# Output projection of the shared layer: from one fp32 pass to three products of split operands, done in two halves of the hidden rows

## The edit

- The output projection's operands are split. Hidden chunks are kept as HIDHIGH and HIDLOW (fp32r), the output weights as SHAREDHIGH and SHAREDLOW; each of the 8 fp32 products of a tile becomes three fp32r products. The bias product stays fp32.
- It is done in two halves: part 0 (chunks 0 to 3 and the bias product) between chunks 3 and 4, part 1 (chunks 4 to 7) at the end. Each part adds its ten tiles to X, so there are 20 adds instead of 10. The output weights come as two loads of half the size.
- Chunk 4 waits for all ten adds of part 0. From chunk 4 on, spans rotate over three pairs of PSUM banks instead of two.
- ScalarE makes a high copy of every late span (and of chunks 0 and 1 and the weights), VectorE the low part; the late branch product goes through the SILU tile in place.
- ScalarE and VectorE split the input weights of chunk 3 ahead of the first half of the output weights.
- The 20 adds of gathered expert rows come 5 each after chunks 4 to 7 (before: 4 each after chunks 3 to 7).

```diff
--- before.py
+++ after.py
@@ -1550,9 +1550,10 @@
         _, WHIGH0, WLOW0, WHIGH1, WLOW1, SHIGH, SLOW, SLOTS, OUT = shared_memory(
             nc, gap("gap1", NT * D), *((n, [128, HC, D], F32R) for n in ("WHIGH0", "WLOW0", "WHIGH1", "WLOW1")),
             ("SHIGH", [128, HC, 128], F32R), ("SLOW", [128, HC, 128], F32R), ("SLOTS2", [128, 2, D], F32), ("OUT2", [128, 2, D], F32))
-        _, HIDLATE, WSHARED, _, RES = shared_memory(
-            nc, gap("gap2", NT * D), ("HIDLATE", [128, HC - 2, N], F32), ("WSHARED", [128, HC, D], F32), gap("gap3", 16384 - (HC - 2) * N - HC * D),
-            ("RES2", [TP, BACK, D], F32))
+        HP = HC // 2
+        _, HIDHIGH, HIDLOW, WSHARED, SHAREDHIGH, SHAREDLOW, _, RES = shared_memory(
+            nc, gap("gap2", NT * D), ("HIDHIGH", [128, HP, N], F32R), ("HIDLOW", [128, HP, N], F32R), ("WSHARED", [128, HP, D], F32),
+            ("SHAREDHIGH", [128, HP, D], F32R), ("SHAREDLOW", [128, HP, D], F32R), gap("gap3", 16384 - 2 * HP * N - 3 * HP * D), ("RES2", [TP, BACK, D], F32))
         sb("first_to_last", [128, NT * D + 16384 + RING * H2 + 2 * 2 * DC * 128], F32)
         HIDN = MID[0:TP, :, :]
         WIN, WINLOW, WHIGH, WLOW = [WIN0, WIN1], [WINLOW0, WINLOW1], [WHIGH0, WHIGH1], [WLOW0, WLOW1]
@@ -1560,7 +1561,6 @@
         WRAW = sb("WRAW", [128, HC, D], F32)
         WINHIGH = [sb(f"WINHIGH{p}", [128, 2, DC, 128], F32R) for p in range(2)]
         HIDFIRST = sb("HIDFIRST", [128, 2, N], F32)
-        HID = lambda j, c0, w: HIDFIRST[:, j, c0:c0 + w] if j < 2 else HIDLATE[:, j - 2, c0:c0 + w]
         SILU = [sb(f"SILU{p}", [128, 512], F32) for p in range(2)]
         XN = sb("XN2", [TP, ROWS, D], F32)
         EB = sb("EB", [R2 + 1, D], F32)
@@ -1589,6 +1589,7 @@
         ex_mm, ex_silu, ex_done = sem("ex_mm"), sem("ex_silu"), sem("ex_done")
         sent = [sem(f"f_sent{i}") for i in range(RING)]
         x_high, x_low, win_high, win_low = sem("x_high"), sem("x_low"), sem("win_high"), sem("win_low")
+        shared_high, shared_low, first_high, first_low, late_high, late_low = sem("shared_high"), sem("shared_low"), sem("first_high"), sem("first_low"), sem("late_high"), sem("late_low")
         in_mm, silu_done, hid_done, shared_mm, shared_added = sem("in_mm"), sem("silu_done"), sem("f_hid_done"), sem("shared_mm"), sem("shared_added")
         slots_in = [sem(f"f_slots_in{q}") for q in range(2)]
         slots_turned = [sem(f"f_slots_turned{q}") for q in range(2)]
@@ -1599,6 +1600,9 @@
         half = lambda h: slice(HC // 2 * h, HC // 2 * (h + 1))
         winv = d["in_w"].rearrange("w (c p) (s j q) -> w j p s c q", p=128, s=2, q=128)
         woutv = d["out_w"].rearrange("e (j p) f -> e p j f", p=128)
+
+        def place(m):
+            return (ER + m) % 3 if m < 6 else 1 + m % 2 if m < 3 * HP else m % 3
 
         def end(engine, e):
 
@@ -1641,12 +1645,15 @@
                     sp.wait_ge(y_copied, g + 3)
                     sp.wait_ge(out_stored, 16 * g + 32)
                     sp.dma_start(rows_out[bass.ds(128 * g, 128), :], OUT[:, bass.ds(g % 2, 1), :].rearrange("p o c -> p (o c)")).then_inc(out_stored, 16)
-                sp.dma_start(WSHARED[:, :, :], woutv[0]).then_inc(shared_in, 16)
+                sp.dma_start(WSHARED[:, :, :], woutv[0][:, 0:HP, :]).then_inc(shared_in, 16)
                 for j in range(4, HC):
                     sp.wait_ge(in_mm, 6 * (j - 1))
                     load_win(j)
+                    if j == HP:
+                        sp.wait_ge(shared_low, 1)
+                        sp.dma_start(WSHARED[:, :, :], woutv[0][:, HP:HC, :]).then_inc(shared_in, 16)
                 for t in range(NT):
-                    sp.wait_ge(shared_added, t + 1)
+                    sp.wait_ge(shared_added, NT + t + 1)
                     sp.dma_start(d["out"][t * TP:(t + 1) * TP, :], k.X[:, t, :]).then_inc(stored, 16)
                 sp.wait_ge(stored, 16 * NT)
 
@@ -1841,10 +1848,10 @@
 
                     for i, (c0, w) in enumerate(SPANS):
                         m = 3 * j + i
-                        b = (ER + m) % 3 if j < 2 else 1 + m % 2
+                        b = place(m)
                         dve.wait_ge(silu_done, m + 1)
                         dve.wait_ge(in_mm, 2 * m + 2)
-                        nc.vector.tensor_tensor(HID(j, c0, w), SILU[m % 2][:, 0:w], bank[2 * b + 1][:, 0:w], ALU.mult).then_inc(hid_done, 1)
+                        nc.vector.tensor_tensor(HIDFIRST[:, j, c0:c0 + w], SILU[m % 2][:, 0:w], bank[2 * b + 1][:, 0:w], ALU.mult).then_inc(hid_done, 1)
 
                 for m in range(5, ER):
                     expert_rows(m)
@@ -1878,18 +1885,50 @@
                     nc.vector.scalar_tensor_tensor(out=k.X[:, t, :], in0=RES[:, n % BACK, :], scalar=D2.WEIGHT[:, r, t:t + 1],
                                                    in1=k.X[:, t, :], op0=ALU.mult, op1=ALU.add).then_inc(back_added, 1)
 
+                def split_first(j):
+
+                    dve.wait_ge(first_high, j + 1)
+                    nc.vector.tensor_tensor(HIDLOW[:, j, :], HIDFIRST[:, j, :], HIDHIGH[:, j, :], ALU.subtract).then_inc(first_low, 1)
+
+                def split_weights(part):
+
+                    dve.wait_ge(shared_high, part + 1)
+                    nc.vector.tensor_tensor(SHAREDLOW[:, :, :], WSHARED[:, :, :], SHAREDHIGH[:, :, :], ALU.subtract).then_inc(shared_low, 1)
+
+                def late_rows(j):
+
+                    for i, (c0, w) in enumerate(SPANS):
+                        m = 3 * j + i
+                        dve.wait_ge(silu_done, m + 1)
+                        dve.wait_ge(in_mm, 2 * m + 2)
+                        nc.vector.tensor_tensor(SILU[m % 2][:, 0:w], SILU[m % 2][:, 0:w], bank[2 * place(m) + 1][:, 0:w], ALU.mult).then_inc(hid_done, 1)
+                        dve.wait_ge(late_high, m - 5)
+                        nc.vector.tensor_tensor(HIDLOW[:, j % HP, c0:c0 + w], SILU[m % 2][:, 0:w], HIDHIGH[:, j % HP, c0:c0 + w],
+                                                ALU.subtract).then_inc(late_low, 1)
+
+                def add_shared(part):
+
+                    for t in range(NT):
+                        dve.wait_ge(shared_mm, NT * part + t + 1)
+                        nc.vector.tensor_tensor(k.X[:, t, :], k.X[:, t, :], bank[2 + t % 4][0:TP, :], ALU.add).then_inc(shared_added, 1)
+
                 chunk_low(2)
+                for j in range(2):
+                    split_first(j)
                 for j in range(2, HC):
                     if j + 1 < HC:
                         chunk_low(j + 1)
-                    shared_rows(j)
-                    for n in range(4 * (j - 3), 4 * (j - 2)):
-                        if n >= 0:
+                    late_rows(j)
+                    if j in (2, HP):
+                        split_weights(j // HP)
+                    if j == HP - 1:
+                        add_shared(0)
+                        dve.wait_ge(shared_added, NT)
+                    if j >= HP:
+                        for n in range(NT * TOP2 * (j - HP) // HP, NT * TOP2 * (j - HP + 1) // HP):
                             add_back(n)
                 dve.wait_ge(back_added, NT * TOP2)
-                for t in range(NT):
-                    dve.wait_ge(shared_mm, t + 1)
-                    nc.vector.tensor_tensor(k.X[:, t, :], k.X[:, t, :], bank[2 + t % 4][0:TP, :], ALU.add).then_inc(shared_added, 1)
+                add_shared(1)
 
             @block.scalar
             def _(act):
@@ -1968,15 +2007,41 @@
                     act.wait_ge(y_mm, g + 1)
                     nc.scalar.activation(OUT[:, bass.ds(g % 2, 1), :], Y[:, bass.ds(g % 2, 1), :], ACT.Copy).then_inc(y_copied, 1)
 
+                def late_rows(j):
+
+                    for i, (c0, w) in enumerate(SPANS):
+                        m = 3 * j + i
+                        act.wait_ge(in_mm, 2 * m + 1)
+                        if m < 8:
+                            act.wait_ge(hid_done, m - 1)
+                        else:
+                            act.wait_ge(late_low, m - 7)
+                        nc.scalar.activation(SILU[m % 2][:, 0:w], bank[2 * place(m)][:, 0:w], ACT.Silu).then_inc(silu_done, 1)
+                        act.wait_ge(hid_done, m + 1)
+                        nc.scalar.activation(HIDHIGH[:, j % HP, c0:c0 + w], SILU[m % 2][:, 0:w], ACT.Copy).then_inc(late_high, 1)
+
+                def split_weights(part):
+
+                    act.wait_ge(shared_in, 16 * (part + 1))
+                    if part:
+                        act.wait_ge(shared_mm, NT)
+                    nc.scalar.activation(SHAREDHIGH[:, :, :], WSHARED[:, :, :], ACT.Copy).then_inc(shared_high, 1)
+
                 chunk_high(2)
+                act.wait_ge(hid_done, 6)
+                for j in range(2):
+                    nc.scalar.activation(HIDHIGH[:, j, :], HIDFIRST[:, j, :], ACT.Copy).then_inc(first_high, 1)
                 for j in range(2, HC):
                     if j + 1 < HC:
                         chunk_high(j + 1)
```

(58 more changed lines are left out.)

## The computation

```python
flat = layernorm(x) * ln_scale + ln_bias                # 1250 x 512
h_shared = swiglu(flat @ shared_in_w.T)                 # 1250 x 1024, silu(a) * b
out_shared = h_shared @ shared_out_w.T + shared_out_b   # 1250 x 512
...                                                     # gates: 2 of 8 experts for each row
h_expert = swiglu(flat @ expert_in_w.T)
routed = cnt @ expert_out_bias
for e in range(8):
    routed = routed + comb[:, e:e+1] * (h_expert @ expert_out_weight[e].T)
x = x + out_shared + routed
```

## The kernel as it stood

| | value |
|---|---|
| median of three runs | 1648.8 us |
| the profiled execution: its own time | 1652.42 us |
| its span | 1650.7 us |
| busy share: TensorE (PE) | 89% |
| TensorE weight loads (PEld) | 67% |
| VectorE (DVE) | 45% |
| ScalarE (ACT) | 39% |
| GpSimd (POOL) | 21% |
| granted TensorE clock, mean | 0.931 of full |
| last expert tile ends, chunk 2 begins on TensorE | about 1474 us, 1477.67 us |
| chunks 2 to 7 on the chain | 85.12 us |
| first matmul of the output projection | 1564.68 us |
| last matmul of the projection ends | 1645.60 us |

### Its profile

The page is one execution under the profiler, slowest core; times in us unless marked ns, Lnnn a source line. Parts: engine busy times, 40 slices in busy tenths (PEclk is TensorE's granted clock), DMA queues, the critical chain, the costliest instruction groups (busy, mean ns, idle before and its releaser), DMA issues. The chain is left out here.

```text
span 1650.7 us, 23005 instructions
## 1 busy us (share of the span) xinstructions
PE 1462.0 (89%) x7448; PEld 1103.9 (67%) x7449; DVE 736.8 (45%) x1438; ACT 644.4 (39%) x1118; POOL 353.2 (21%) x339
## 2 busy tenths in 40 slices
PE   5988799769999955799999899996999999989998
PEld 3565455555666634678778778775787788768833
DVE  6978540256000145566765765668541222223300
ACT  0123222414555531576775775764311222221100
POOL 0000000004322364211111111110022546653200
PEclk9999799756999985799999999998899999999999
DMA  3000695033666662042343433460243556654211
GB/s 93 0 0 0 268 409 214 25 108 103 211 204 219 202 203 82 19 67 42 57 70 45 57 57 40 55 153 1 78 99 101 169 193 205 203 182 110 62 31 31
DMA packets 114375, 184.39 MB, mean 112 GB/s; under 512 B 23264, under 2 KB 45792, under 8 KB 114305
## 3 DMA queue, kind: packets, MB, share of 16 engines
q0 software_dynamic: 39952, 72.72, 20.1%
q1 hardware_dynamic: 74333, 110.73, 19.3%
q10 hardware_dynamic: 20, 0.00, 0.0%
HBM read 95.01 MB, written 70.41 MB: 100 GB/s over the span
## 5 line engine op out<-in xcount | busy, mean ns | idle before, releaser
L1223 POOL DMA_DIRECT2D X<-OUTS x70 | 59.3, 848 | 366.7 <-ACT OUTS L1374 301.6
L1287 DVE TENSOR_TENSOR PTL<-turn,PTH 125x1000 fp32r<-125x1000 f32 (+1 forms) x160 | 121.8, 803 | 34.7 <-ACT PTH L1387 34.2
L275 PE MATMUL pA<-hot_src,hot_dst 125*125 125x500 bf16 (+1 forms) x576 | 114.9, 359 | 22.2 <-DVE hot_src L232 22.2
L1266 DVE CUSTOM_DVE_ANT_0 PROB<-score,NM 125x1250 f32<-125x1250 f32 x80 | 116.4, 1455 | 17.2 <-PE score L1469 17.1
L1387 ACT ACTIVATE PTH<-turn 125x1000 fp32r<-125x1000 f32 (+1 forms) x160 | 102.0, 690 | 52.5 <-PE turn L1504 52.2
L1092 PEld LDWEIGHTS mbank<-SLOTST,W 128*128 128x128 f32 x752 | 93.0, 197 | 42.9 <-issue 41.8
L984 DVE SCALAR_TENSOR_TENSOR X<-RES,m_WEIGHT,X 125x512 f32<-125x512 f32 x40 | 30.0, 751 | 200.2 <-DMA RES<-m_rows_out,m_INDEX 199.8
L275 PEld LDWEIGHTS pA<-hot_src,hot_dst 125*125 125x125 bf16 x576 | 74.5, 143 | 60.8 <-DVE hot_src L232 32.2
L1504 PE MATMUL turn<-IDENT,PROB 125*125 125x125 f32 x800 | 106.5, 282 | 9.7 <-DVE PTL L1287 9.0
L1366 ACT ACTIVATE PROB<-PROB,TOP 125x1250 f32<-125x1250 f32 x80 | 107.2, 1340 | 15.5 <-DVE TOP L1266 14.8
L1504 PEld LDWEIGHTS turn<-IDENT,PROB 125*125 125x125 f32 x800 | 99.0, 195 | 18.1 <-issue 17.6
(11 more groups left out here) (375 smaller groups left out, 2897.8 us busy)
## 6 DMA issues: line engine op xcount, KB each, us to landing
X<-OUTS POOLq DMA_DIRECT2D x70, 250.0 KB, 4.0
W<-w SPq DMA_DIRECT2D x32, 512.0 KB, 4.5
WRAW<-out_w POOLq DMA_DIRECT2D x16, 1024.0 KB, 7.0
f_rows_in<-BLANK SPq DMA_DIRECT2D x2, 7424.0 KB, 50.9
m_rows_out<-BLANK SPq DMA_DIRECT2D x1, 14080.0 KB, 38.0
SLOTS<-f_rows_in SPq DMA_DIRECT2D x50, 256.0 KB, 2.7
m_rows_out<-OUT SPq DMA_DIRECT2D x47, 256.0 KB, 3.4
f_rows_out<-BLANK SPq DMA_DIRECT2D x1, 6912.0 KB, 44.7
```

Source lines behind the costliest of these rows:

```text
L275: last = nc.tensor.matmul(blocks5(out), hot_dst[:, s * TP:(s + 1) * TP], five(hot_src[:, s * N + c0:s * N + c0 + w]), start=opening and s ...
L1266: nc.vector.tensor_tensor_reduce(out=five(PROB[u % 3][:, :]), in0=blocks5(score[0:TP, 0:1280]), in1=five(k.NM[:, u % NT, :]), scale=1.0, s ...
L1287: nc.vector.tensor_tensor(pt_tiles(PTL, u, t0, n), turn_tiles(t0, n), pt_tiles(k.PTH, u, t0, n), ALU.subtract).then_inc(prob_low, 1)
```

## A guess before measuring

TensorE was taken to bound the end: ten projection tiles fall from 81.1 to 65.9 us, 15.2 us less; with about 0.8 us of wait added and some 0.6 us gone, net about 15 us, giving 1634 us, range 1630.5 to 1639.

## Measured

Change in run time: -0.77%.

The changed kernel takes 1636.48 us (median of six runs, 1634.48 to 1638.12) against 1648.43 us for the kernel before (median of six, 1646.22 to 1652.59). The ratio is 0.9923, 95% interval 0.9908 to 0.9938, which is 10.2 to 15.2 us less. The profiled execution has a span of 1636.0 us, before 1650.7 us.

A forecast was written before the change was run, and what follows sets the result against it.

The forecast's parts named there:

- about 15 us: Whole kernel: net gain, from 15.2 us removed, about 0.8 us of new wait and some 0.6 us of old wait gone.
- the one named: Output projection: TensorE sets the end, and replacing a tile's eight fp32 products by 24 split ones removes 15.2 us.
- wait between the halves: Start of chunk 4: waits for the first half's last add, 0.69 us, and its signals, about 0.8 us.
- wait of 0.65 us for the last hidden span: Ahead of the old projection: its wait for the last hidden span, some 0.6 us, goes.
- The price of a split product: Projection tiles: twelve split products take 2.77 us, as twelve fp32r products of 512 columns do in the expert loop.
- the forecast of 65.9 us: Output projection: ten tiles at 3.82 us in the first half and 2.77 us in the second.
- 15.2 us were forecast to go: Output projection: ten tiles fall from 81.1 us to 65.9 us.
- The splits: Chunks: splits bring VectorE to some 8.6 us and ScalarE to some 5 us in 14 us, without holding TensorE.
- The stores: Stores now follow each other three times as fast; up to 3 us left for them and stalls at the seams.
- The slow side: Split products at the lower clock throughout: 55 us more than forecast, ending at 1689 us; chance of slower 0.015.

## Afterwards

### Why the prediction was right, and where it was off

**The main cause.** The forecast was 1634 us, between 1630.5 and 1639; measured are 1636.48 us. That is 11.95 us less than the kernel before by the medians, where about 15 us were forecast. The cause is the one named: the output projection is bound by TensorE, and three fp32r products are cheaper than one fp32 product. Eight fp32 products of a tile took 7.06 us, its 24 split ones take 2.98 + 2.80 us. With the products alone put back to fp32, and halves, splits, banks and adds left as changed, the kernel took 1650.75 us (ratio to the kernel before 1.0006, interval 0.9985 to 1.0028), and TensorE's time from the first to the last product grew by 12.80 us. From chunk 2 to the last matmul that kernel took 168.32 us in its trace, the kernel before 167.93 us. So that step accounts for the whole gain and the new arrangement for none of it.

**What the path gained and lost.** In the two traces the projection's products went from 80.92 us to 40.11 + 28.04 = 68.15 us, 12.77 us less. The new wait between the halves costs 0.86 us, and a wait of 0.65 us for the last hidden span ahead of the projection is gone. The transposes are 0.15 us shorter. That is 12.7 us. The stretch from chunk 2 to the last matmul shrank by 13.40 us; the other 0.7 us lie in the products of chunks 2 to 7 (85.12 us before, 29.27 + 55.17 = 84.44 us now). They are luck and not the change: over the six traces taken with the change chunks 2 and 3 took 29.08 to 30.27 us, as the granted clock came back sooner or later. The chain of the kernel before:

```profile
1477.67 85.12 PE fbank L2052 x432
1562.80 0.03 issue
...
1563.45 1.01 PE fbank L2093 x8
...
1564.68 6.87 PE fbank L2099 x16
1571.55 1.05 PE fbank L2102 x2
1572.60 7.06 PE fbank L2099 x16
```

**The price of a split product was right, the tile of the first half was not.** The forecast took 2.77 us for twelve split products, from an expert loop whose products all go over 128 rows, and 1.05 us for the bias product, from the old projection: 3.82 us a tile. Measured are 4.03 us, from the second tile on. The product of 9 rows costs its neighbours something: it starts 0.32 us after the product ahead of it, and the first product after it and the one after that are 0.33 us apart, elsewhere 0.23 us. TensorE's timeline of the changed kernel (L2172 is the bias product, two instructions):

```profile
1517.18 0.39 PE L2167 MATMUL fbank<-SHAREDHIGH,HIDLOW 128*125 128x512 f32 x1
1517.50 1.12 PE L2172 MATMUL fbank<-EB,WRAW 9*125 9x512 f32 x2
1518.55 0.50 PE L2167 MATMUL fbank<-SHAREDHIGH,HIDHIGH 128*125 128x512 f32 x1
1518.88 0.40 PE L2167 MATMUL fbank<-SHAREDLOW,HIDHIGH 128*125 128x512 f32 x1
```

The trace before had shown it, as 7.06 us for eight products in tiles that follow a bias product, against 6.87 us in the first tile. The sum read the 7.06 us as the price of the products and left the same 0.19 us out on the new side. That is 9 x 0.19 = 1.7 us of the 2.2 us by which ten tiles missed the forecast of 65.9 us; the other 0.5 us are 2.79 and 2.80 instead of 2.77 us for twelve products. A further 0.2 us were on the old side: ten tiles at 8.11 us are 81.1 us, and the trace has 80.92 us, as the first tile was shorter. Together these are why 15.2 us were forecast to go and 12.77 us went.

**Why a bias product costs so much.** My first reading, weight loads around an fp32 product that stay exposed, fell: with the bias products in fp32r the gaps stayed and a tile took 3.40 us, where thirteen products at 0.233 us are 3.03 us. With the bias product in fp32 but over 128 rows, zeros below the ninth, a tile took 0.86 + 2.78 = 3.64 us and the projection lost 3.71 us. So the gaps go with a product over 9 operand rows among products over 128, 0.37 us a tile (3.71 us in ten tiles). The Trainium skill, page "TensorEngine Tiling (Array Packing)", section "Key Properties", says that a change of tiling mode drains TensorE. Idle gaps on both sides of the product would fit that, but no trace shows whether 9 rows mean another mode, and no run tells a drain apart from another cause tied to the row count. Why the 9 rows cost this stays open.

**The wait between the halves was sized right.** Forecast was 0.8 us, measured 0.86 us. With that wait moved one span later, to where the banks are in fact the same, the stretch from the first split product to the last was 0.91 us shorter.

**The splits cost nothing, as forecast.** The forecast gave VectorE some 8.6 us of work in 14 us and ScalarE some 5 us. From 1574 to 1588 us they had 8.72 and 4.42 us. The stretch ahead of it, 1560 to 1574 us, had 9.92 and 5.54 us (VectorE 10.33 us if one reads 1562 to 1576 us), since it holds the split of the second half of the output weights as well, one subtract of 2.29 us on VectorE, which the forecast's sum left out. It held nothing up: TensorE has no idle time within the chunks. With a second subtract and a second copy for every span of chunks 3 to 7, TensorE's time from the first split product to the last was 124.19 us, where it is 124.18 us without. The stores, which follow each other faster now, cost nothing that the trace shows either: 5.1 us lie between the last matmul and the end in both traces.

**The slow side did not come.** The forecast's way to slower was that split products run at the lower clock. The granted clock was 1.00 over both halves, the higher of the two levels (2.4 GHz).

**What the median leaves open.** The ratio's interval allows 10.2 to 15.2 us. The stage's own gain by the trace, 12.7 us without the chance part, lies within; the forecast of 15 us does too, at its edge. Medians alone would not have shown the missing 2 us. The traces did, since the scatter lies ahead of the stage: chunk 2 began between 1466.96 and 1477.67 us in the seven traces, and no edit changes the work of the expert loop before it.

### What to carry to other kernels

Where TensorE is busy without a gap and a product is plain fp32, three fp32r products of split operands are worth it as soon as other engines have room for the splits: 5.8 us instead of 7.06 us for eight products of 512 columns here, with VectorE busy about 10 of 14 us at most. Price a stage from a tile that has the same neighbours as the new one, and look at whether the first tile of the old stage differs from the later ones: that difference is a cost of the neighbourhood, and it stays when the rest shrinks. A product over few rows in the middle of full ones can be cheaper padded with zeros: here a tile took 3.64 us with the 9 rows padded to 128 and 4.03 us without.

### What the runs showed of the hardware that was not expected

- An fp32 product over 9 rows and 512 columns costs 1.05 us and delays the products behind it by 0.19 us; the same product over 128 rows costs 0.86 us and delays nothing. The timeline of weight loads shows the difference. First the changed kernel, then the kernel with 128 rows (start us, us, engine, line, operation, idle time ahead of it):

```profile
1516.94 0.18 PEld L2167 LDWEIGHTS fbank<-SHAREDHIGH,HIDLOW 128*125 128x125 f32 x1
1517.50 0.29 PEld L2172 LDWEIGHTS fbank<-EB,WRAW 9*125 9x125 f32 x2 [0.37 <-issue]
1518.54 0.18 PEld L2167 LDWEIGHTS fbank<-SHAREDHIGH,HIDHIGH 128*125 128x125 f32 x1 [0.76 <-issue]
```

```profile
1512.05 0.18 PEld L2169 LDWEIGHTS fbank<-SHAREDHIGH,HIDLOW 128*125 128x125 f32 x1
1512.29 0.42 PEld L2174 LDWEIGHTS fbank<-EB,WRAW 128*125 128x125 f32 x2
1512.95 0.19 PEld L2169 LDWEIGHTS fbank<-SHAREDHIGH,HIDHIGH 128*125 128x125 f32 x1 [0.24 <-issue]
```

With 9 rows the load waits until 1517.50 us, when the product itself starts; with 128 rows it starts 0.24 us after the load ahead of it, while an earlier product runs. The load of 9 rows isn't shorter than one of 128: 0.180 against 0.186 us on average. The Trainium skill, page "TensorE: Matmul & The Clock Gate", section "LDWEIGHTS (loading the stationary operand)", says that the time goes with the columns and not with the rows, and the trace agrees as to the rows. The same page, section "The mechanism", says in its list that a load overlaps products in flight only when it goes to another group of rows, and just ahead of the list it also allows a load into a background weight buffer. Here loads over all 128 rows start while an earlier product over all 128 rows runs, so the "only" does not hold; whether a background buffer is at work no trace shows.

- Two chunks of the same 144 products took 29.08 to 30.27 us from trace to trace, by when the granted clock came back; the four chunks behind them took 55.13 to 55.19 us. TensorE had stood for 3.41 us ahead of them. Over their first 5 us the granted clock was 0.50, the lower of the two levels (1.2 GHz), in the three traces with 30.16 to 30.27 us. In the changed kernel, with 29.27 us, it was 0.78 and 0.54 in the two halves of these 5 us, and in the run with 29.08 us 0.50 and 0.90. From 7.5 us on it was 1.00 in all of them.
